# Fetching the values of an attention unit as one stripe instead of four patches

## The chip, the cores and the metric

The kernel runs on one core of a Trainium2 chip. The metric is the device time of one execution in microseconds (us), of which the median of several runs is given. The core's engines are TensorE (PE in the rows; PEld is its weight load), VectorE (DVE), ScalarE (ACT), GpSimd (POOL) and SyncE (SP). SP and ACT issue the transfers here, each on a queue of its own; the transfers are then moved by 16 DMA engines. In the rows, SPq and ACTq stand for what the instruction sequencers of SP and ACT do, issuing a transfer for instance.

## The reference, cut to what matters

Four layers work on an image of 4 x 32 x 32 x 32: a selective scan with four directions, a whitening of the channels, a channel attention over 2 x 2 cells, and a block with neighbourhood attention (4 heads of 8 channels, a window of 7 x 7 keys for each query) followed by an MLP. The change lies in the neighbourhood attention:

```
qkv = (x @ qkv_w + qkv_b).reshape(B, H, W, 3, nh, hd)
...
kwin = key[:, :, idx_i][:, :, :, :, idx_j]
vwin = val[:, :, idx_i][:, :, :, :, idx_j]
attn = jnp.einsum('nhijc,nhiajbc->nhijab', q, kwin)
...
attn = jax.nn.softmax(attn.reshape(B, nh, H, W, k * k), axis=-1)
out = jnp.einsum('nhijab,nhiajbc->nhijc', attn, vwin)
```

So each query needs the keys and the values of the 49 tokens around it, and what is fetched here are the values.

## The kernel before, in words

All is float32. The attention works on tiles of 4 x 4 queries. The windows of the 16 queries of a tile lie in one window of 10 x 10 tokens (KW = 10, NK = 100 keys). There are 8 x 8 tiles; four tiles side by side (TPG = 4) make a unit, and the 16 units (NU) are handled one after the other: unit u has the tile row u // 2 and the left or right half of it.

Each engine has its own instruction list, written out by hand in a loop over steps k, with semaphores between the engines. In step k, PE computes the scores of unit k (`scores`, L1297), turns the scores of unit k - 1 (`turn_scores`, L1312) and, in `weigh`, multiplies the weights of unit k - 2 with its values (L1331) and sums the weights (L1335). DVE adds the bias table (L873) and takes the row maxima (L882), POOL subtracts them (L365), ACT takes the exponentials (L572) and the inverse sums (L541, L543), DVE scales the result (L894).

The values of all tokens are computed by `values` (PE), copied to the tile `vt` by DVE (semaphore `s_vt`) and written by SP to `vrows` in the DRAM, in two halves (L320, semaphores `s_vrows`). The matmul of L1331 wants the 100 keys of a tile's window on 100 partitions. So each tile's 10 x 10 patch of tokens is fetched back from `vrows`, 100 rows of 128 floats (512 bytes, four images of 32 channels), by `fetch_window` (L304). SP fetches the patches 0 and 1 of every unit, ACT the patches 2 and 3. SP's 32 fetches stand one after the other behind the write of the second half; ACT's stand in its loop, six of them ahead of step 0's work and two in each later step. The patches lie in the parts of GC and ud that are free by then, with a place of its own for every unit, and the semaphore `s_win[u]` counts the four patches of a unit.

Around the first units ACT also scales the queries into `qbd` (L533), copies the second half of the keys out of PSUM (L555, semaphore `s_kc`), and copies the second half of the queries (L558). PE computes those second halves in the steps 1 (`keys(1, 7)`, L1258) and 2 (`queries(1, 7)`, L1253); `queries(1, 7)` waits for L555, since both use the PSUM bank 7.

Of the kernel before, what the change touches and what calls it, by code (L numbers as in the profile page):

```python
# [13 lines left out]
P = 128  # L14
NB, IMG, DM = 4, 32, 32
L = IMG * IMG
# [16 lines left out]
KW = QT + WIN - 1  # L33
NK = KW * KW
QN = QT * QT
TPG = 4
NU = NT * NT // TPG
SPAN = TPG * QN
CHUNK = 4 * SPAN
HID = 128  # L40
NEG = -1.0e30


W_CONV = [("winr", P), ("wtap", 3 * P), ("convb", 1), ("alog", ND)]
# [17 lines left out]
def win_base(t):  # L62

    return min(max(QT * t - WIN // 2, 0), IMG - KW)
# [23 lines left out]
def build(nc, xrows, wconv, wearly, wlate, consts, rpbx, vrows, out):  # L88
# [5 lines left out]
    with ExitStack() as ctx:  # L94
        def sb(name, shape):
            return ctx.enter_context(nc.sbuf_tensor(name, shape, F32))

        def sem(name):
            return ctx.enter_context(nc.semaphore(name))
# [4 lines left out]
        def bank(n, k=1, p0=0, p1=P):  # L104
            return ps[p0:p1, n * BANK:(n + k) * BANK]
# [17 lines left out]
        ud = sb("ud", [P, NB, L])  # L123
        zs = sb("zs", [P, 2, L])
        GC = sb("GC", [P, 2, NB, L])
# [78 lines left out]
        res = zs[:, 0, :]  # L204
        eps5 = sb("eps5", [P, 1])

        def vwin(u, j, b):

            rows_ = GC[:, 1] if u < NU // 2 else ud
            at = (u % (NU // 2)) * TPG * P + j * P + DM * b  # L210
            return rows_[0:NK, at // L, at % L:at % L + DM]


        s_wc, s_we, s_wl, s_cs = sem("s_wc"), sem("s_we"), sem("s_wl"), sem("s_cs")
# [38 lines left out]
        s_vrows = [sem(f"s_vrows{hf}") for hf in range(2)]  # L253
        s_win = [sem(f"s_win{u}") for u in range(NU)]

        s_S, s_add, s_max, s_sub = sem("s_S"), sem("s_add"), sem("s_max"), sem("s_sub")
        s_T2, s_pT, s_PV, s_lsum, s_rc, s_om = (sem("s_T2"), sem("s_pT"), sem("s_PV"), sem("s_lsum"), sem("s_rc"),
                                                sem("s_om"))
# [12 lines left out]

        AVB = ((6, 6), (7, 0))

        WIN_SP, WIN_ACT = (0, 1), (2, 3)

        PARTS = (slice(0, HALF), slice(HALF, 3 * HALF // 2), slice(3 * HALF // 2, L))
        CHUNKS = tuple(slice(c * CHUNK, (c + 1) * CHUNK) for c in range(4))

# [16 lines left out]

        image = vrows.rearrange("(h w) n -> h w n", w=IMG)

        def fetch_window(queue, u, j):

            ty, tx = u // 2, TPG * (u % 2) + j  # L300
            a, b = win_base(ty), win_base(tx)
            rows_ = GC[:, 1] if u < NU // 2 else ud
            at = (u % (NU // 2)) * TPG * P + j * P
            queue.dma_start(rows_[0:NK, at // L, at % L:at % L + P], image[a:a + KW, b:b + KW, :]).then_inc(s_win[u], 16)  # L304

        block = ctx.enter_context(nc.Block())

        @block.sync
        def _(sp_):
            sp_.dma_start(wc[:, :], wconv).then_inc(s_wc, 16)  # L310
            for b in range(NB):
                sp_.dma_start(xbuf[:, b * XR:(b + 1) * XR], xrows[:, b * XR:(b + 1) * XR]).then_inc(s_x[b], 16)
                if b == 1:
                    sp_.dma_start(we[:, :], wearly).then_inc(s_we, 16)
            sp_.dma_start(cs[:, :], consts).then_inc(s_cs, 16)
            sp_.dma_start(wl[:, :], wlate).then_inc(s_wl, 16)
            sp_.dma_start(bias[:, :, :, :].rearrange("p y s n -> p (y s n)"), rpbx).then_inc(s_rpb, 16)
            for hf in range(2):
                sp_.wait_ge(s_vt, hf + 1)
                sp_.dma_start(vrows.rearrange("(c p) n -> p c n", p=P)[:, 4 * hf:4 * hf + 4],  # L320
                              vt[:, 4 * hf:4 * hf + 4]).then_inc(s_vrows[hf], 16)
            for u in range(NU):
                if u in (0, 6):
                    sp_.wait_ge(s_vrows[u // 6], 16)
                for j in WIN_SP:
                    fetch_window(sp_, u, j)
            for n, cols in enumerate(PARTS):
                sp_.wait_ge(s_res, n + 1)
                sp_.dma_start(out[:, cols], res[:, cols]).then_inc(s_out, 16)
            sp_.wait_ge(s_out, 16 * len(PARTS))  # L330
# [38 lines left out]
        def _(act):  # L369
# [135 lines left out]
            def norm_squares(s, n, cols, centred):  # L505
                act.wait_ge(s["xc"], n + 1)
                return act.activation(sq[:, cols], centred, ACT.Square)

            def norm_scale(s, n, cols, var):

                act.wait_ge(s["var"], n + 1)
                act.activation(rstd[:, cols], var, ACT.Ln, bias=eps5[:, :]).then_inc(s["sd"], 1)
                act.wait_ge(s["sd"], n + 1)
                act.activation(rstd[:, cols], rstd[:, cols], ACT.Exp, scale=-0.5).then_inc(s["r"], 1)  # L514
# [7 lines left out]
            def queries_of(h, x0, x1):  # L522

                n = (x1 - x0) * QT
                src_ = bank(4)[:, x0 * QT:x0 * QT + n] if x1 <= 4 * QX else qt
                return (qbd[:, x0:x1, h, :], src_.rearrange("p (x q) -> p x q", q=QT))
# [9 lines left out]
            def inverse_sums(u):  # L536

                act.wait_ge(s_PV, u + 1)
                if u >= 2:
                    act.wait_ge(s_om, u - 1)  # L540
                act.activation(lsum[:, u % 2, :], bank(6)[:, 4 * SPAN:5 * SPAN], ACT.Ln).then_inc(s_lsum, 1)  # L541
                act.wait_ge(s_lsum, u + 1)
                act.activation(rc[:, u % 2, :], lsum[:, u % 2, :], ACT.Exp, scale=-1.0).then_inc(s_rc, 1)  # L543

            for k in range(NU + 2):
                u = k - 1
                if k in (0, 5):
                    act.wait_ge(s_vrows[k // 5], 16)
                for w_ in ((0, 1) if k == 0 else (k + 1,)):
                    if w_ < NU:  # L550
                        for j in WIN_ACT:
                            fetch_window(act, w_, j)
                if k == 1:
                    act.wait_ge(s_Kp, 2)
                    act.activation(kc[:, HALF:L], bank(7), ACT.Identity, bias=qkvb[:, 1:2]).then_inc(s_kc, 1)  # L555
                if k == 2:
                    act.wait_ge(s_Qp, 2)
                    act.activation(qt[:, :], bank(7), ACT.Identity, bias=qkvb[:, 0:1]).then_inc(s_qt, 1)  # L558
                for c in range(3):
                    if k == 4 * c + 8:  # L560
                        norm_squares(ln[1], c, CHUNKS[c], bank(7)[:, CHUNK:2 * CHUNK]).then_inc(ln[1]["sq"], 1)
                    if k == 4 * c + 9:
                        norm_scale(ln[1], c, CHUNKS[c], bank(7)[:, 0:CHUNK])
                if 2 <= k <= NU:
                    inverse_sums(k - 2)
                if 0 <= u < NU:
                    for ab in range(2):
                        n = 2 * u + ab
                        act.wait_ge(s_T2, n + 1)
                        if u >= 2:  # L570
                            act.wait_ge(s_PV, u - 1)
                        act.activation(pT[:, n % 4, :], bank(4 + ab, 1, 0, NK), ACT.Exp).then_inc(s_pT, 1)  # L572
                if 3 <= k < 7:
                    h = k - 3
                    act.wait_ge(s_qt, 1)
                    act.activation(*queries_of(h, 4 * QX, 8 * QX), ACT.Copy,
                                   scale=w("bhm", c0=h, c1=h + 1)).then_inc(s_qbd, 1)
# [346 lines left out]
        def _(pe):  # L924
# [391 lines left out]
            def weigh(u):  # L1316

                pe.wait_ge(s_pT, 2 * u + 2)
                pe.wait_ge(s_win[u], 16 * TPG)
                if u == 0:  # L1320
                    pe.wait_ge(s_vt, 1)
                if u >= 1:
                    pe.wait_ge(s_om, u)

                def weights(b):
                    n = (2 * u + b // 2) % 4
                    return pT[:, n, b % 2 * TPG * DI:(b % 2 + 1) * TPG * DI]

                for j in range(TPG):
                    for b in range(NB):  # L1330
                        mm(bank(6, 1, DM * b, DM * b + DM)[:, j * DI:(j + 1) * DI], vwin(u, j, b),  # L1331
                           weights(b)[:, j * DI:(j + 1) * DI], start=True, stop=True)
                for h in range(HEADS):
                    for b in range(NB):
                        last = mm(bank(6, 1, DM * b, DM * b + DM)[:, 4 * SPAN:5 * SPAN],  # L1335
                                  w("hones", 0, NK, DM * h, DM * h + DM),
                                  weights(b).rearrange("p (x h q) -> p h x q", h=HEADS, q=QT)[:, h],
                                  start=(h == 0), stop=(h == HEADS - 1))
                last.then_inc(s_PV, 1)
# [201 lines left out]
```

## Time and profile before

| what | value |
|---|---|
| median of three runs | 194.6 us (192.43 to 195.25) |
| the profiled execution's own time | 194.13 us |
| its span, first to last instruction | 192.3 us |
| PE busy | 173.9 us, 90% of the span |
| ACT busy | 113.4 us, 59% |
| DVE busy | 125.1 us, 65% |
| moved by DMA | 8.08 MB |
| mean granted clock of PE | 0.979 of full speed |

Busy shares count work, not the issuing of transfers: an ACT that issues transfers is idle in the busy rows, and the issuing stands under ACTq. The attention lies in the last part of the span, from about 118 us to 178 us; from 178 us on the rest of the MLP follows. The execution's own time is 1.83 us longer than the span.

### The profile page before, as it was taken

To read this page: it belongs to the slowest core of one execution; us is meant where nothing else is said; L and a number is where in the kernel's file an instruction comes from. 1 tells how busy PE (TensorE), PEld (TensorE's weight loads), DVE (VectorE), ACT (ScalarE), POOL (GpSimd) and SP (SyncE) were. 2 spreads that over 40 slices of the span, in tenths; PEclk is the share of its full clock that TensorE was granted. 3 is DMA by queue.
4 is the path that set the end of the run, shared out by engine and by line. 5 is a ranking of instruction groups with operands and counts; after the bars stand their busy time and mean duration, and the time that the engine had idled before them with its cause. 6 is when DMAs were issued, how large, how long until landed. Compare 5 with 4: busy or idle time off the path is not lost.

```text
span 192.3 us, 5349 instructions
## 1 busy us (share of the span) xinstructions
PE 173.9 (90%) x2304; PEld 98.5 (51%) x2304; DVE 125.1 (65%) x200; ACT 113.4 (59%) x179; POOL 41.1 (21%) x45
## 2 busy tenths in 40 slices
PE   7989997997799997999899987788999999999982
PEld 7423322321133325567286425477788787786720
DVE  1075989999999977732623524948658768753321
ACT  5269979999932543200475276465654636537892
POOL 2003421244400000000000000355554455433000
PEclk9999999699999999699999999999999999999998
DMA  6930000000000000000000001343333111100003
GB/s 200 349 163 0 0 3 0 0 0 0 2 2 3 0 0 0 0 0 3 0 0 0 3 0 55 103 115 95 107 93 107 36 37 39 32 18 3 3 0 109
DMA packets 9846, 8.08 MB, mean 42 GB/s; under 512 B 864, under 2 KB 8544, under 8 KB 9824
## 3 DMA queue, kind: packets, MB, share of 16 engines
q1 hardware_dynamic: 6304, 6.11, 9.8%
q10 hardware_dynamic: 3520, 1.64, 3.0%
q8 instruction: 18, 0.29, 0.6%
q14 instruction: 4, 0.03, 0.1%
HBM read 6.70 MB, written 1.05 MB: 40 GB/s over the span
## 4 chain that ended last, share of the span: by engine, by line
PE 60%; DVE 15%; ACT 12%; issue 8%; ACTq 3%; DVEq 0%
PE ps L930 6%; PE ps L936 6%; PE ps L1312 6%; PE ps L1331 5%; PE ps L1335 4%; DVE bt L632 4%; DVE xc L639 4%; PE ps L1349 3%; PE ps L993 3%; ACTq L304 3%; PE ps L1297 3%; PE ps L981 2%; PE ps L1204 2%; PE ps L948 2%; PE ps L1221 2%
## 5 line engine op out<-in xcount | busy, mean ns | idle before, releaser
L365 POOL TENSOR_TENSOR xbuf<-xbuf,nmx 128x400 f32<-128x400 f32 x32 | 27.0, 852 | 95.4 <-DVE nmx L882 94.7
L1046 PE MATMUL ps<-yb,cs 128*128 128x512 f32 x32 | 17.5, 673 | 0.8 <-DVE b L709 0.4
L882 DVE TENSOR_REDUCE nmx<-xbuf 128x4 f32<-128x400 f32 x32 | 17.7, 559 | 0.0
L873 DVE TENSOR_TENSOR xbuf<-ps,bias 128x400 f32<-128x400 f32 x32 | 16.8, 566 | 1.1 <-PE ps L1297 0.9
L1312 PE MATMUL ps<-cs,xbuf 128*100 128x128 f32 x128 | 17.4, 278 | 0.1
L572 ACT ACTIVATE xbuf<-ps 100x512 f32<-100x512 f32 x32 | 17.2, 589 | 0.2
L930 PE MATMUL ps<-cs 128*128 128x128 f32 (+1 forms) x50 | 16.4, 439 | 0.0
L993 PE MATMUL ps<-ud,we 64*64 64x512 f32 x80 | 12.9, 695 | 2.3 <-DVE yb L649 1.8
L1312 PEld LDWEIGHTS ps<-cs,xbuf 128*100 128x100 f32 x128 | 13.3, 128 | 2.3 <-POOL xbuf L365 0.9
L541 ACT ACTIVATE lsum<-ps 128x64 f32<-128x64 f32 x15 | 3.3, 221 | 16.7 <-PE ps L1335 16.7
L936 PE MATMUL ps<-xbuf,wkx 128*128 128x512 f32 x24 | 12.2, 656 | 0.0
L1046 PEld LDWEIGHTS ps<-yb,cs 128*128 128x128 f32 x32 | 5.7, 199 | 12.6 <-issue 9.9
L649 DVE TENSOR_TENSOR yb<-xc,ps 128x1024 f32<-128x1024 f32 x7 | 11.3, 1614 | 0.0
L1297 PE MATMUL ps<-yz,GC 32*64 32x100 f32 x512 | 9.6, 256 | 1.3 <-DVE xbuf L873 1.3
L1335 PE MATMUL ps<-xbuf,cs 100*32 100x64 f32 x512 | 10.5, 219 | 0.0
L842 DVE TENSOR_TENSOR xn<-ps,rstd 128x256 f32<-128x256 f32 (+1 forms) x6 | 3.1, 511 | 11.0 <-ACT rstd L514 11.0
L639 DVE TENSOR_TENSOR_SCAN xc<-dA,bt 128x1024 f32<-128x1024 f32 x4 | 9.8, 2455 | 0.0
L930 PEld LDWEIGHTS ps<-cs 128*128 128x128 f32 x50 | 7.6, 195 | 2.7 <-issue 2.1
L1335 PEld LDWEIGHTS ps<-xbuf,cs 100*32 100x32 f32 x512 | 8.6, 110 | 0.1
L338 POOL COPY GC<-GC 128x1024 f32<-128x1024 f32 x3 | 6.1, 2031 | 11.9 <-DVE bt L632 11.9
L1297 PEld LDWEIGHTS ps<-yz,GC 32*64 32x64 f32 x512 | 6.5, 130 | 4.1 <-issue 2.5
L379 ACT ACTIVATE ud<-ps,wc 64x512 f32<-64x512 f32 x8 | 5.5, 683 | 4.7 <-PE ps L936 4.5
(220 smaller groups left out, 329.8 us busy)
## 6 DMA issues: line engine op xcount, KB each, us to landing
xbuf<-xrows SPq DMA_DIRECT2D x4, 272.0 KB, 4.6
GC<-vrows ACTq DMA_DIRECT2D x16, 50.0 KB
GC<-vrows SPq DMA_DIRECT2D x16, 50.0 KB
ud<-vrows SPq DMA_DIRECT2D x16, 50.0 KB
ud<-vrows ACTq DMA_DIRECT2D x16, 50.0 KB
bias<-rpbx SPq DMA_DIRECT2D x1, 600.0 KB, 8.1
wl<-wlate SPq DMA_DIRECT2D x1, 566.5 KB, 7.3
cs<-consts SPq DMA_DIRECT2D x1, 538.0 KB, 6.3
```

The lines of the kernel that those rows point to most:

```text
L365: pool.tensor_tensor(s3, s3, nmx[:, n % 4, :].unsqueeze(2).to_broadcast([P, TPG, NK]), ALU.add).then_inc(s_sub, 1)
L572: act.activation(pT[:, n % 4, :], bank(4 + ab, 1, 0, NK), ACT.Exp).then_inc(s_pT, 1)
L639: dve.tensor_tensor_scan(xc[:, g % 2, :], decays[g % 4], bt[:, g % 2, :], 0.0, ALU.mult, ALU.add).then_inc(s_scan, 1)
L873: dve.tensor_tensor(sbS[:, n % 4, :].rearrange("p (b k) -> p b k", b=2), bank(2 * ab, 2).rearrange("p (b k) -> p b k", b=2)[:, :, 0:2 * NK ...
L882: dve.tensor_reduce(nmx[:, n % 4, :], sbS[:, n % 4, :].rearrange("p (m k) -> p m k", k=NK), AX.X, ALU.max, negate=True).then_inc(s_max, 1)
L930: mm(bank(n)[:, 0:cols], w("ident"), cs[:, 0:cols], start=True, stop=True)
L936: last = mm(bank(CONV[b]), wkx[:, kx, :], xr[:, b, :, kx:kx + IMG], start=(kx == 0), stop=(kx == 2))
L993: last = mm(bank(n + hf, 1, DI * d, DI * d + DI), w(name, DI * hf, DI * hf + DI), v, start=True, stop=True)
L1046: last = mm(bank(ACC[jp] + hf), w("ident"), yv[:, rows[hf], :], start=(g % ND == 0), stop=(g % ND == ND - 1), skip_group_check=True)
L1297: last = mm(bank(b, 1, DI * par, DI * par + DI)[:, s * NK:(s + 1) * NK], qbd[r, x0:x0 + QT].rearrange("p r h q -> p (r h q)"), window(kc, ...
L1312: last = pe.transpose(bank(4 + ab, 1, 0, NK)[:, m * P:(m + 1) * P], sbS[:, n % 4, m * NK:(m + 1) * NK], w("ident"))
L1335: last = mm(bank(6, 1, DM * b, DM * b + DM)[:, 4 * SPAN:5 * SPAN], w("hones", 0, NK, DM * h, DM * h + DM), weights(b).rearrange("p (x h q) ...
```

## The change

A unit's four tiles stand side by side, so their patches overlap: in the left half of a tile row they begin at the columns 0, 1, 5 and 9, in the right half at 13, 17, 21 and 22. After the change one transfer brings a stripe for each unit: for each of the 100 keys of the first tile's window, the ten tokens that begin at that key (1280 floats, 5120 bytes). The value row of the same key in another tile's window is then found on the same partition, up to nine tokens further on. All stripes are issued by SP. They use six slots, three in GC and three in ud; from unit 6 on, SP waits until `weigh` of the unit that last used the slot is done. ACT issues no transfers any more, and PE waits for one transfer per unit.

```
+SW = KW * P
...
+        def stripe(u):
+            rows_ = (GC[:, 1] if u % 6 < 3 else ud[:, :, :]).rearrange("p b n -> p (b n)")
+            return rows_[0:NK, u % 3 * SW:(u % 3 + 1) * SW]
...
-            at = (u % (NU // 2)) * TPG * P + j * P + DM * b
-            return rows_[0:NK, at // L, at % L:at % L + DM]
+            at = (win_base(TPG * (u % 2) + j) - win_base(TPG * (u % 2))) * P + DM * b
+            return stripe(u)[:, at:at + DM]
...
-            queue.dma_start(rows_[0:NK, at // L, at % L:at % L + P], image[a:a + KW, b:b + KW, :]).then_inc(s_win[u], 16)
+        def fetch_stripe(queue, u):
+            first = image[win_base(u // 2):win_base(u // 2) + KW, win_base(TPG * (u % 2)):, :]
+            src = bass.AP(first.tensor, first.offset, [[IMG * P, KW], [P, KW], [1, SW]])
+            queue.dma_start(stripe(u), src).then_inc(s_win[u], 16)
...
             for u in range(NU):
                 if u in (0, 6):
                     sp_.wait_ge(s_vrows[u // 6], 16)
-                for j in WIN_SP:
-                    fetch_window(sp_, u, j)
+                if u >= 6:
+                    sp_.wait_ge(s_PV, u - 5)
+                fetch_stripe(sp_, u)
...
-                if k in (0, 5):
-                    act.wait_ge(s_vrows[k // 5], 16)
-                for w_ in ((0, 1) if k == 0 else (k + 1,)):
-                    if w_ < NU:
-                        for j in WIN_ACT:
-                            fetch_window(act, w_, j)
...
-                pe.wait_ge(s_win[u], 16 * TPG)
+                pe.wait_ge(s_win[u], 16)
```

The first place where the order moves is ACT at the begin of its attention loop. Before:

```order
L533 ACTIVATE GC<-ps,qbm,cs 128x96x4 x4
L304 DMA GC<-vrows 100x1x128 x6
L555 ACTIVATE yz<-ps,qkvb 128x512
L572 ACTIVATE xbuf<-ps 100x512 x2
L304 DMA GC<-vrows 100x1x128 x2
L558 ACTIVATE yz<-ps,qkvb 128x512
```

And now (the line numbers shift by a few):

```order
L535 ACTIVATE GC<-ps,qbm,cs 128x96x4 x4
L551 ACTIVATE yz<-ps,qkvb 128x512
L568 ACTIVATE xbuf<-ps 100x512 x2
L554 ACTIVATE yz<-ps,qkvb 128x512
L543 ACTIVATE lsum<-ps 128x64
```

The six transfers between the queries' scaling and the keys' copy are gone, and so are the two behind the first exponentials.

The second place is SP behind the writes of the values. Now:

```order
L321 DMA vrows<-Fs 128x4x128 [waits s_vt] x2
L305 DMA GC<-vrows 100x1x1280 [waits s_vrows0]
L305 DMA GC<-vrows 100x1x1280 x2
L305 DMA ud<-vrows 100x1x1280 x3
L305 DMA GC<-vrows 100x1x1280 [waits s_PV,s_vrows1]
L305 DMA GC<-vrows 100x1x1280 [waits s_PV] x2
L305 DMA ud<-vrows 100x1x1280 [waits s_PV] x3
```

Here 32 transfers of 100 x 128 floats (16 into GC, 16 into ud, without a wait for `weigh`) became 16 of 100 x 1280, of which the first six go out together and each later one when its slot is free. The orders on PE, DVE and POOL stay as they were.

## Rows read from the trace of the kernel before

**Rows 1.** The page: the span, then PE's busy tenths in 40 slices.

```profile
span 192.3 us, 5349 instructions
PE   7989997997799997999899987788999999999982
```

**Rows 2.** Windows: per stretch, busy us of each engine (instructions), PE's clock, DMA.

```profile
core 0: us, PE busy (x) PEld busy (x) DVE busy (x) ACT busy (x) POOL busy (x), PEclk, DMA share, GB/s
126.00:130.00 4.00, 3.52 (x117) 3.02 (x111) 2.06 (x5) 3.24 (x8) 1.65 (x2) 1.00 0.36 103
130.00:140.00 10.00, 9.07 (x349) 7.43 (x333) 7.91 (x17) 6.45 (x16) 5.46 (x7) 1.00 0.36 103
140.00:150.00 10.00, 10.00 (x328) 8.23 (x326) 7.06 (x16) 5.47 (x15) 4.77 (x6) 1.00 0.34 96
```

**Rows 3.** Chain of waits from 113 us on: start, us, what; first its shares.

```profile
by line: PE ps L1312 14.1%; PE ps L1331 11.3%; PE ps L1335 9.9%; PE ps L1349 8.2%; ACTq L304 6.9%; PE ps L1297 6.6%; ACT GC L533 4.0%; ACT xbuf L572 3.8%; issue 3.0%; ACT yb L582 2.7%; PE ps L1253 2.6%; ACT bt L588 2.5%; ACT rstd L512 1.9%;
...
121.60 0.56 ACT GC L533
...
125.06 0.75 ACTq L304
...
125.86 0.70 ACT yz L555
...
126.60 1.16 PE ps L1253 x8
...
130.00 0.49 ACTq L304
...
130.53 0.65 PE ps L1331 x32
...
136.54 0.65 PE ps L1331 x32
137.19 0.70 PE ps L1335 x32
137.89 1.01 PE ps L1312 x8
```

**Rows 4.** Timeline around the first weigh: start, us, engine, line, [idle before <- releaser].

```profile
123.26 1.12 PE L1258 MATMUL ps<-xn,wqg 128*128 128x512 f32 x2
124.22 1.37 PE L1312 MATMUL ps<-cs,xbuf 128*100 128x128 f32 x8
125.52 0.60 PE L1297 MATMUL ps<-yz,GC 32*64 32x100 f32 x32
126.60 1.16 PE L1253 MATMUL ps<-xn,wqg 128*128 128x128 f32 x8 [0.48 <-ACT yz L555]
126.92 0.60 ACT L572 ACTIVATE xbuf<-ps 100x512 f32<-100x512 f32 x1
127.69 0.66 PE L1331 MATMUL ps<-xbuf,GC 100*32 100x64 f32 x32
```

**Rows 5.** Source view of L304, ACT's issues: duration ns min/median/max, first and last start.

```profile
L304 ACTq DMA_DIRECT2D GC<-vrows x16: 752/756/1320, 120.6 to 139.7; - x16
```

**Rows 6.** Timeline of SP; then the page's row on vrows (KB, us to landing).

```profile
121.64 0.38 SPq L320 DMA_DIRECT2D vrows<-Fs  x1
122.06 0.91 SPq L304 DMA_DIRECT2D GC<-vrows  x1
vrows<-Fs SPq DMA_DIRECT2D x2, 256.0 KB, 2.3
```

**Rows 7.** DMA queues (q1 SP, q10 ACT): packets, MB, share of 16 engines' span.

```profile
q1 hardware_dynamic: 6304, 6.11, 9.8%
q10 hardware_dynamic: 3520, 1.64, 3.0%
```

**Rows 8.** Source view of L1331, PE: duration ns min/median/max, first and last start.

```profile
L1331 PE MATMUL ps<-xbuf,GC x256: 218/219/244, 127.7 to 151.0; 100*32 100x64 f32 x128
L1331 PE MATMUL ps<-xbuf,ud x256: 218/219/244, 154.2 to 178.5; 100*32 100x64 f32 x128
```

More of the change, by code:

```diff
@@ L205, in build @@
         eps5 = sb("eps5", [P, 1])
+        def stripe(u):
+            rows_ = (GC[:, 1] if u % 6 < 3 else ud[:, :, :]).rearrange("p b n -> p (b n)")
+            return rows_[0:NK, u % 3 * SW:(u % 3 + 1) * SW]
         def vwin(u, j, b):
-            rows_ = GC[:, 1] if u < NU // 2 else ud
-            at = (u % (NU // 2)) * TPG * P + j * P + DM * b
-            return rows_[0:NK, at // L, at % L:at % L + DM]
+            at = (win_base(TPG * (u % 2) + j) - win_base(TPG * (u % 2))) * P + DM * b
+            return stripe(u)[:, at:at + DM]
         s_wc, s_we, s_wl, s_cs = sem("s_wc"), sem("s_we"), sem("s_wl"), sem("s_cs")
@@ L272, in build @@
         AVB = ((6, 6), (7, 0))
-        WIN_SP, WIN_ACT = (0, 1), (2, 3)
         PARTS = (slice(0, HALF), slice(HALF, 3 * HALF // 2), slice(3 * HALF // 2, L))
@@ L296, in build @@
         image = vrows.rearrange("(h w) n -> h w n", w=IMG)
[L298 to L303, printed above, removed]
-            queue.dma_start(rows_[0:NK, at // L, at % L:at % L + P], image[a:a + KW, b:b + KW, :]).then_inc(s_win[u], 16)
+        def fetch_stripe(queue, u):
+            first = image[win_base(u // 2):win_base(u // 2) + KW, win_base(TPG * (u % 2)):, :]
+            src = bass.AP(first.tensor, first.offset, [[IMG * P, KW], [P, KW], [1, SW]])
+            queue.dma_start(stripe(u), src).then_inc(s_win[u], 16)
         block = ctx.enter_context(nc.Block())
```

## The prediction

> **What bounds the kernel now.** I read the page first: PE is busy nearly everywhere, and the span is 192.3 us of an execution of 194.13 us [rows 1]. Then the windows, for the stretch in which the values are used: from 140 us PE has not a gap (10.00 of 10.00 us), between 126 and 140 us it has 0.48 and 0.93 us of gaps [rows 2]. So nothing that ScalarE or a transfer does after 140 us can be worth anything unless it comes so late that PE stops; what can be won lies ahead. Third the chain of waits [rows 3]. There the issuing of the patches by ScalarE stands with 6.9% of the stretch from 113 us on, a good 5 us. Its largest piece runs from the end of the queries' scaling (121.60 + 0.56 = 122.16) to the copy of the keys at 125.86: 3.7 us in which ScalarE only issues transfers, each taking about 0.76 us [rows 3, 5]. A reader who takes the chain's share for a gain would promise 5 us. The timeline says how long PE really stood still for it [rows 4]: PE did the second half of the keys (to 124.38), turned the scores of unit 0 (to 125.59), computed the scores of unit 2 (to 126.12), and only then waited, 0.48 us, for ScalarE's copy L555. All that work did not need ScalarE.
>
> **The change, part by part.**
>
> *ScalarE loses 32 issues.* The first six stand ahead of L555 in its order. Without them L555 can start when its input is there, at 123.26 + 1.12 = 124.38, and ends 0.70 later, at 125.08 instead of 126.56 [rows 3, 4]. The exponentials of unit 0 then wait for PE's turning of the scores (125.59) and, at about 0.6 us [rows 4] behind it, end near 126.2 instead of 126.92 + 0.60 = 127.52. PE can begin L1253 right after its scores, at 126.12 instead of 126.60. Its length stays, so `weigh` of unit 0 begins at 127.69 - 0.48 = 127.21, and by then the exponentials are done. This is **-0.48 us**, and it is all: PE's own work covers the other 1.0 us by which L555 gets earlier. From there on everything hangs on PE's list and moves with it.
>
> The other 26 issues, some 26 x 0.76 = 20 us of ScalarE's sequencer [rows 5], I cost at **nothing**. They stand behind a step's exponentials and ahead of the wait for PE's next sums. From 140 us PE has no gap that they could have made [rows 2]. Between 126 and 137 us PE does wait for ScalarE once a unit, and the chain puts 0.49 us of an issue right ahead of `weigh` at 130.53 [rows 3]. But in ScalarE's order that issue comes after the exponentials that PE waits for, so it runs beside them and not before them.
>
> Here the Trainium skill may be laid beside it: "DMA: Bandwidth & Descriptors", in the section on issuing engines, says that issuing from several engines saves only the sequencer's issue time, which is usually small relative to the transfer. By that sentence the sum would be 0; by the row of PE's wait it is 0.48, and the row decides, as six issues in a row were longer than the work that covered them.
>
> *SyncE issues 16 stripes instead of 32 patches.* Nothing stands behind them in its order but the output at the end. The one date that matters is that of stripe 0. The write of the second half is issued at 121.64 and lands 2.3 us later, at 123.94. The stripe's issue follows at 122.06 and takes, if it is like that of the patch, 0.91 us, to 122.97 [rows 6]. The stripe's rows stand behind that write in the same queue, so I let them move from 124.0 on.
>
> How long does a stripe move? It has 100 rows of 5120 bytes, 0.512 MB. ScalarE's queue shows how such a transfer is split: 3520 packets for 32 patches are 3200 rows and 320 more, ten a patch, which I read as one closing packet for each of ten engines [rows 7]. So I take ten of the 16 engines for a stripe too, with ten rows each, or 51.2 KB an engine. The rate of an engine comes from the queues. 16 engines over 192.3 us are 3077 engine-us. ScalarE's patches took 3.0% of it, 92 us for 1.64 MB: 17.8 KB per us. SyncE's queue took 9.8%, 302 us for 6.11 MB; without its own 32 patches, taken like ScalarE's, it is 4.47 MB in 209 us: 21.4 KB per us, mostly for rows of some KB [rows 7]. A stripe therefore takes 51.2 / 21.4 = **2.4 us**, as its long rows are nearest to the second rate; 2.9 us at the patches' rate; and 1.5 us if all 16 engines took part. Stripe 0 lands at 126.4 (125.5 to 126.9), ahead of 127.21. Stripe u lands at 124.0 + 2.4 (u + 1); its `weigh` comes at 130.53 - 0.48 = 130.05 for unit 1, 136.06 for unit 3 [rows 3], and near 177.4 for unit 15, whose last matmul started at 178.5 [rows 8], 0.65 us into its 32. That is later than the stripe in each case. The pause until a slot is free costs nothing, as it ends six units ahead. **Sum: 0.**
>
> *More bytes.* 3.28 MB of values become 8.19 MB. Could this slow the engines that read the tiles? L1331 takes 218/219/244 ns in the first half (about 100 GB/s moved) and the same to the nanosecond in the second [rows 2, 8]. **Nothing**, while the bound from above is the rival on late stripes, below.
>
> **Sum:** 194.13 - 0.48 = 193.65, which I round to **193.7 us**. The profiled execution lies 0.5 us under the median of the three runs, 194.6, and inside their spread, so the median of new runs may lie anywhere within about 1.4 us of it.
>
> **Rivals.**
>
> *A. The stripes come too slowly (slower).* A stripe may take longer than a unit. The decisive point is p, the time of one stripe. The first units are 3.0 us apart (130.53, then two units later 136.54 [rows 3]): above p = (136.06 - 124.0) / 4 = 3.0 us unit 3 waits, and above p = (177.4 - 124.0) / 16 = 3.34 us each further 0.1 us costs 1.6 us at the end. If two of the ten engines were often in each other's way and the stripe went at half of the patches' and long rows' mean rate, 19.6 / 2 = 9.8 KB per us, p would be 5.2 us and the end 124.0 + 83.2 - 177.4 = 29.8 us late: 193.65 + 29.8 = 223. With a mild form, p = 3.7 us, it is 5.8 us late: **199.5 us**. For it speaks that no row shows 5-KB rows on ten engines with the next transfers queued up behind. Against it speaks that the patches, into the same 100 partitions by ten engines, ran at 17.8 KB per us, not at half of the long rows' rate [rows 7]. Chance 0.08. By the Trainium skill ("SBUF — State Buffer", on the DMA port swizzle) partitions 32 apart, in groups of four, share one of 16 ports of some 27 GB/s; engines that write to partitions 10 and 40 at the same moment would halve each other's rate. Two sharing a port all the time would give 51.2 / 13.6 = 3.8 us, an estimate from that page, and about 201 us; the patches' rate does not show such a halving.
>
> *B. Stripe 0 alone comes late (no change).* If its issue is slower than the patch's, or its first rows start later, by 0.8 us and more, PE waits at 127.21 and the gain is gone: 194.1 us; with 2 us more, 195.5. For it: six stripes are queued at once, and if they were moved side by side rather than one after the other, the first would be late by several times 2.4 us. Against it: the write of the second half, with patches close behind it, still landed 2.3 us after its issue [rows 6]. Chance 0.10.
>
> *C. The chain's share is a real wait (faster).* If all of the 6.9% of the stretch of 80 us, 5.5 us, were on the path, the time would be 194.13 - 5.5 = **188.6 us**. For it: the chain says so. Against it: PE's gaps in 126 to 140 us, 1.4 us in all, could not hold it, and after 140 us there are none [rows 2]. Chance 0.04.
>
> **How the numbers follow.** The forecast (-0.5 us) gets 0.78, A 0.08, B 0.10, C 0.04. Two per cent, about what a measurement of this kernel can tell from no change, is 3.9 us. The forecast and B lie within it, A beyond 3.9 us for p above 3.6 us, C beyond on the other side. Faster 0.05, same 0.88, slower 0.07. For the range I take the forecast's 193.7 with the runs' own spread of 1.4 us on both sides and a little more on the upper side for B and a mild A: 191.9 to 196.2.
>
> **What would show it.** Right: the copy of the keys starts at about 124.4, PE's wait of 0.48 us ahead of L1253 is gone, `weigh` of unit 0 begins near 127.2 without a wait for a transfer, its matmuls keep 219 ns, PE is without gaps from 140 us on, and a stripe lands some 4 us after its issue when the queue is empty. Wrong: a PE wait at L1331 that a DMA ends, at unit 0 only (B) or growing from unit to unit (A); or a chain that is shorter by several us (C). The issue of a stripe taking much over 0.9 us would also break the date of stripe 0.

## The result, and the profile after

The changed kernel takes **198.77 us** (median of four runs, 197.88 to 199.33) against 194.22 us for the kernel before (median of four, 192.43 to 195.25). The ratio is 1.031, with a 95% interval of 1.026 to 1.035: slower, where a gain of half a microsecond was forecast. The profiled execution took 198.65 us, against 194.13 before. Executions of one kernel differ by 1 to 2% with the share of the time for which PE is granted its full clock, so a median is taken over all runs, and a ratio compares the fast ones with runs of the kernel before made beside them (medians 194.0 to 195.2 us).

The page of the changed kernel first: the span, the busy tenths of PE, what the DMA engines moved in 40 slices, and the queues (SP's q1, and q8, which brings instructions).

```profile
span 196.9 us, 5302 instructions
PE   7989988997799997999799876868999999999982
GB/s 199 397 100 0 0 3 0 0 0 0 2 2 3 0 0 0 0 0 3 0 0 0 0 3 71 185 205 244 258 254 167 124 164 135 5 3 3 3 0 107
q1 hardware_dynamic: 4544, 12.67, 18.7%
q8 instruction: 18, 0.29, 0.6%
```

PE has lost tenths in the slice from 128 to 133 us: a 6, where [rows 1] has eights from 125 to 135 us. The windows say how much, and show more behind it (PE alone: busy us and instructions, PE's clock, DMA share, GB/s):

```profile
126.00:130.00 4.00, 3.23 (x107) 1.00 0.63 205
130.00:140.00 10.00, 7.63 (x307) 1.00 0.65 237
140.00:150.00 10.00, 10.00 (x305) 1.00 0.64 240
150.00:160.00 10.00, 9.39 (x305) 1.00 0.45 140
160.00:170.00 10.00, 9.45 (x295) 1.00 0.36 106
```

Beside [rows 2] the traffic in 130 to 140 us has more than doubled (237 GB/s against 103), and PE has 2.37 us of gaps there where it had 0.93. It also has gaps from 150 us on, where before it was busy for 10.00 of 10.00 us up to 170. The clock is full, so it is no part of this. From `weigh` of unit 15 to the end both kernels need the same, 14.2 us, so the loss lies in the units. I measure it from here on by two dates in each trace: the start of `weigh(0)` and the time from there to the start of `weigh(15)`. They are 127.69 and 50.38 us before, 128.14 and 54.48 us now: 0.45 us lost ahead of the units and 4.10 us in them, together 4.55 of the 4.6 us by which the span has grown.

The timeline of PE shows where. L1327 is `weigh`'s product with the values (L1331 before), L1331 its sums, L1293 the scores, L1249 the second half of the queries (L1253 before); columns as in [rows 4].

```profile
126.21 1.16 PE L1249 MATMUL ps<-xn,wqg 128*128 128x128 f32 x8
128.14 0.65 PE L1327 MATMUL ps<-xbuf,GC 100*32 100x64 f32 x32 [0.77 <-issue]
...
132.33 0.65 PE L1327 MATMUL ps<-xbuf,GC 100*32 100x64 f32 x32 [1.55 <-DMA GC<-vrows]
...
135.17 0.54 PE L1327 MATMUL ps<-xbuf,GC 100*32 100x64 f32 x22 [0.21 <-ACT xbuf L568]
136.12 0.35 PE L1327 MATMUL ps<-xbuf,GC 100*32 100x64 f32 x9 [0.41 <-issue]
...
152.60 0.42 PE L1293 MATMUL ps<-yz,GC 32*64 32x100 f32 x12 [0.47 <-issue]
...
161.79 0.47 PE L1327 MATMUL ps<-xbuf,ud 100*32 100x64 f32 x18 [0.26 <-issue]
...
165.87 0.65 PE L1331 MATMUL ps<-xbuf,cs 100*32 100x64 f32 x30 [0.27 <-issue]
```

Three things are to be seen. L1249 no longer waits for ScalarE: the forecast gain is there. Two waits follow ahead of `weigh(0)` and `weigh(1)`, 0.77 and 1.55 us, and the second is put down to a stripe. But the others stand **in the middle of runs**: after 22 of 32 matmuls of one line, after 20 of 32, 13 of 32, 2 of 32. A program waits for a stripe ahead of the first matmul of `weigh`, never after its 22nd, and no semaphore is named there. That is no wait that the program wrote.

The matmuls themselves have kept their length (source view of L1327; duration ns min/median/max, first and last start), and SP's issue takes what a patch's took (0.75 us in the median of L305, as in [rows 5]):

```profile
L1327 PE MATMUL ps<-xbuf,GC x288: 216/219/244, 128.1 to 179.5; 100*32 100x64 f32 x144
```

The chain of waits (start, us, what) tells a plainer story, and a wrong one, as the experiments 3 and 10 show: one long transfer ahead of `weigh(1)`, which starts at 132.33.

```profile
123.17 8.62 DMA GC<-vrows
131.79 0.54 issue
```

### The profile page after: what moved, and what is told of

It reads as the page before. It is cut to its first block, busy times and chain, and to the rows that moved or that the text cites. A ratio compares the mean times of both kernels' runs of the same rounds, so it can differ in the third digit from the quotient of the medians.

```text
span 196.9 us, 5302 instructions
## 1 busy us (share of the span) xinstructions
PE 175.5 (89%) x2304; PEld 99.1 (50%) x2304; DVE 125.7 (64%) x200; ACT 114.7 (58%) x179; POOL 41.1 (21%) x45
## 2 busy tenths in 40 slices
DMA packets 4566, 12.99 MB, mean 66 GB/s; under 512 B 384, under 2 KB 1664, under 8 KB 4544
## 3 DMA queue, kind: packets, MB, share of 16 engines
q1 hardware_dynamic: 4544, 12.67, 18.7%
## 4 chain that ended last, share of the span: by engine, by line
PE 59%; DVE 17%; ACT 9%; issue 8%; DMA 4%; SPq 1%; DVEq 0%; ACTq 0%
PE ps L926 6%; PE ps L932 6%; PE ps L1308 6%; PE ps L1327 5%; DMA GC<-vrows 4%; DVE xc L635 4%; DVE bt L628 4%; PE ps L1331 4%; PE ps L1345 3%; PE ps L989 3%; PE ps L1293 3%; PE ps L977 2%; PE ps L1200 2%; PE ps L944 2%; PE ps L1217 2%
## 5 line engine op out<-in xcount | busy, mean ns | idle before, releaser
L1293 PE MATMUL ps<-yz,GC 32*64 32x100 f32 x512 | 10.0, 257 | 1.8 <-DVE xbuf L869 1.3
L1331 PE MATMUL ps<-xbuf,cs 100*32 100x64 f32 x512 | 11.2, 219 | 0.3 <-issue 0.3
L1331 PEld LDWEIGHTS ps<-xbuf,cs 100*32 100x32 f32 x512 | 8.9, 110 | 0.8 <-issue 0.8
L1327 PE MATMUL ps<-xbuf,GC 100*32 100x64 f32 x288 | 6.2, 222 | 3.4 <-DMA GC<-vrows 1.5
L1293 PEld LDWEIGHTS ps<-yz,GC 32*64 32x64 f32 x512 | 6.7, 130 | 4.8 <-issue 3.2
```

Of the source, the lines that this page charges most:

```text
L1293: last = mm(bank(b, 1, DI * par, DI * par + DI)[:, s * NK:(s + 1) * NK], qbd[r, x0:x0 + QT].rearrange("p r h q -> p (r h q)"), window(kc, ...
```

## The theory, and its rivals

Count matmuls between the mid-run gaps. From 132.33 to 136.12 there are 32 + 32 + 8 + 32 + 22 = 126; from 161.79 to 165.87 there are 127 (19 + 32 + 8 + 32 + 2 + 32 + 2). Each comes with a weight load, so that is 252 to 254 instructions and a few waits. The fetch queue q8 brings 0.29 MB in 18 packets, 16 KB each; from 129 to 175 us one comes every 3.7 to 5.1 us. 18 times 252 is 4536, close to the 4608 matmuls and weight loads that PE runs in all, so q8 can be PE's. **Theory T**: PE's own instructions come in blocks of 16 KB by a DMA; the 126 or 127 pairs are such a block; and a block comes late when the DMA engine that carries it has much of a stripe to move first. The Trainium skill says the first half ("Runtime: NRT & Kernel Launch", section "Instruction fetch mechanics"): blocks of 16 KiB, 256 instructions, which the sequencer fetches over its own DMA queue; the trace agrees with the 16 KB, and with the 256 as far as 252 to 254 and a few waits can. It goes on that crossing a block is "mostly hidden". Before the change the trace agrees, as PE has no gap from 140 to 170 us ([rows 2] show the first 10 us of them); after it, it does not.

Rivals: the stripes themselves are late (what the chain says); the new order of issues or the six slots make the waits; the traffic slows the engines' reads whatever they run; it is the form of the transfers (long rows, few of them), not the bytes.

I go by the time from `weigh(0)` to `weigh(15)` beside the medians, as it lies at full clock in every trace but that of experiment 3. Each is read from one trace. Kernels that fetch short patches alone come out between 50.4 and 51.8 us there, with single gaps of 0.2 to 0.4 us, so less than 1.5 us says nothing.

## The experiments

**1. The bytes away, all else kept.** Every stripe is cut to its first token: same issues, slots and waits, a tenth of the bytes. This kernel leaves out the fetch of the other nine tokens.

```diff
-src = bass.AP(first.tensor, first.offset, [[IMG * P, KW], [P, KW], [1, SW]])
-queue.dma_start(stripe(u), src)
+src = bass.AP(first.tensor, first.offset, [[IMG * P, KW], [P, KW], [1, P]])
+queue.dma_start(stripe(u)[:, 0:P], src)
```

> Leaves out nine of the ten tokens of every stripe: each of the 16 transfers fetches 100 rows of 512 bytes, with the same issues, slots and waits as the changed kernel (the values of the other tokens are whatever the slot holds). Theory T: the bytes of the stripes cost the time, in two ways: the first stripes land later than PE wants them, and the fetches of PE's own instruction list (queue q8, blocks of 16 KB) come late beside them, which makes gaps in the middle of PE's runs of matmuls. With a tenth of the bytes both go, and what is left is the predicted gain: 0.5 us under the kernel before, ratio 0.995 to 1.000. Rival S (SyncE's waits for a free slot and the change of the order cost the time): still near 1.03.

Measured: 193.45 us, ratio 0.988 [0.974, 1.003]; 50.70 us from `weigh(0)` to `weigh(15)`. The windows of PE:

```profile
130.00:140.00 10.00, 9.10 (x347) 1.00 0.09 24
150.00:160.00 10.00, 10.00 (x328) 1.00 0.07 20
160.00:170.00 10.00, 10.00 (x326) 1.00 0.04 9
```

The gaps from 150 us on are gone, and 130 to 140 is back at the 0.9 us of [rows 2]. Neither the order nor the slots cost anything; the bytes do.

**2. The bytes alone, in the kernel before.** Seven stripes into a tile that nobody reads then, beside units 8 to 15 of the kernel before. Nothing in the units waits for them.

```diff
+for u in range(9, NU):
+    sp_.wait_ge(s_PV, u - 5)
+    ...
+    src = bass.AP(first.tensor, first.offset, [[IMG * P, KW], [P, KW], [1, KW * P]])
+    sp_.dma_start(yb[0:NK]..., src).then_inc(s_idle, 16)
```

> The kernel before, with its 64 patches, and seven idle transfers of 100 rows of 5120 bytes that SyncE issues behind its patches, paced by the units 4 to 10, into a tile that nothing reads. No engine but ScalarE at the very end (long after they landed) waits for them. Theory T: the mere traffic delays the fetch of PE's instructions, so PE, which had no gap between 140 and 170 us, gets gaps of 0.1 to 0.5 us, one in about 126 matmuls, 1 to 2.5 us in all: ratio 1.005 to 1.013. Rival L (only waits for the landing of a stripe and for slots cost time): no gap, 1.00. Rival W (the writes of long rows slow PE's reads of the same memory): no gaps, but the matmuls of the weighing take longer than their median of 219 ns.

Measured: 200.45 us, ratio 1.023 [1.009, 1.037]; 55.98 us in the units, 5.6 more than before and over twice the 1 to 2.5 that were expected. A further 1.13 us lies behind them, where ScalarE waits for the last idle transfer, which is the test's own doing. The timeline of PE (L1340 is the product with the values, L1344 the sums):

```profile
153.65 0.65 PE L1340 MATMUL ps<-xbuf,ud 100*32 100x64 f32 x32 [0.97 <-issue]
...
159.09 0.47 PE L1340 MATMUL ps<-xbuf,ud 100*32 100x64 f32 x18 [1.35 <-issue]
...
164.27 0.65 PE L1344 MATMUL ps<-xbuf,cs 100*32 100x64 f32 x30 [1.37 <-issue]
```

The gaps stand ahead of the same instructions as in the changed kernel: 18 matmuls before the end of unit 9's product, 30 before the end of unit 10's sums. Transfers for which no instruction of the units waits stop PE, at places fixed by its program. The total rate is not what counts: in 160 to 170 us it was 114 GB/s, hardly more than the 96 to 103 of [rows 2], which made no such gap.

**3. The program of PE shifted.** If the gaps are borders of blocks, more matmuls ahead of the units must move them. `keep_warm` gets 28 more matmuls (2332 in all, not 2304), long before the units.

```diff
-            keep_warm(3, 2)
+            keep_warm(3, 16, 64)
```

> The changed kernel, with two idle warm-up matmuls of 512 columns, ahead of the attention, cut into sixteen of 64 columns: the same columns, but PE's list is longer by 14 matmuls there (28 of the trace's records). Theory T: the gaps in the middle of PE's runs stand at block borders of the list, so each moves by 28 records toward the front: the one behind the 22nd record of the weighing of unit 2 goes to the 26th of the scores ahead of it, the one behind the 20th record of the scores of unit 9 goes to the end of the weighing ahead of it. If the gap ahead of the weighing of unit 1 is the fetch as well, part of it moves into the scores ahead; if it is stripe 1 alone, it stays whole. Rivals L and W: the gaps stay where they are. Time within 0.5 us of the changed kernel, 1.02 to 1.035.

```profile
130.69 0.65 PE L1327 MATMUL ps<-xbuf,GC 100*32 100x64 f32 x32 [0.75 <-issue]
...
132.73 0.39 PE L1293 MATMUL ps<-yz,GC 32*64 32x100 f32 x4
134.64 0.59 PE L1293 MATMUL ps<-yz,GC 32*64 32x100 f32 x28 [1.51 <-issue]
135.16 1.00 PE L1327 MATMUL ps<-xbuf,GC 100*32 100x64 f32 x32
...
162.03 0.58 PE L1293 MATMUL ps<-yz,GC 32*64 32x100 f32 x26
165.19 0.39 PE L1293 MATMUL ps<-yz,GC 32*64 32x100 f32 x6 [2.59 <-issue]
```

The gap that stood ahead of `weigh(1)` now stands 28 matmuls earlier, behind the fourth of 32 scores, and `weigh(1)` at 135.16 follows with no wait. So the 8.62 us that the chain gives to a stripe were not what PE waited for: the block came later than the stripe. The gap that stood in `weigh(9)`, at 161.79, has moved too: it stands behind the 26th of 32 scores, 27 matmuls earlier, and is 2.59 us long, at full clock. The 0.75 us ahead of `weigh(0)` stayed in its place; that one is stripe 0. The two gaps that the expectation names, in `weigh(2)` and in the scores of unit 9, show nowhere in this trace. The time was missed as well: 200.63 and 204.31 us, where half a microsecond around 198.8 was expected. In the profiled run, the slower, PE fell to the lower of its two clock levels at 88, 135 and 166 us; the other run's clock was full, and why it is 1.9 us longer than the changed kernel stays open.

**4. The other half of the change alone.** SyncE issues everything and ScalarE nothing, but the tokens stay the four that are used, in three transfers a unit.

```diff
-                for j in WIN_SP:
-                    fetch_window(sp_, u, j)
+                for j, n in (((0, 2), (2, 1), (3, 1)), ((0, 1), (1, 1), (2, 2)))[u % 2]:
+                    fetch_window(sp_, u, j, n)
```

> The kernel before, with ScalarE's transfers gone and three transfers a unit by SyncE: the two tiles whose windows begin one column apart share one transfer of 100 rows of 1024 bytes, the other two keep their patches. 48 transfers, the bytes and the places of the kernel before, no waits for slots. The prediction's first term by itself: -0.48 us, as the copy of the keys needs no longer wait for six issues, with unit 0's values landing near 126.3 us, ahead of the weighing at 127.2. Ratio 0.995 to 1.000, PE's wait ahead of L1253 gone, no new gaps in 140 to 170 us. If the move of the issues to SyncE were itself the loss: above 1.01.

Measured: 193.95 us, ratio 1.000 [0.994, 1.007], 12 runs; 51.19 us in the units. In the windows of its PE the wait ahead of L1249 is gone (4.00 of 4.00 us busy, 3.52 in [rows 2]):

```profile
126.00:130.00 4.00, 4.00 (x116) 1.00 0.25 58
130.00:140.00 10.00, 9.15 (x347) 1.00 0.32 93
```

The 32 issues of ScalarE are worth no more than the half microsecond forecast, which drowns in the scatter.

**5 to 7. How the bytes lie on the engines.** The idle transfers of experiment 2 again, with the same number of bytes a row but other rows: 95 of them go to five engines, 96 to sixteen, and the same half megabyte in 1000 rows of 512 bytes stays on ten.

```diff
-src = ... [[IMG * P, KW], [P, KW], [1, KW * P]]     # 100 rows of 5120 B
+src = ... [[P, NK - 5], [1, KW * P]]                # five engines
+src = ... [[P, NK - 4], [1, KW * P]]                # sixteen engines
+src = ... [[P, NK], [P, KW], [1, P]]                # ten engines, 1000 rows
```

> As the kernel with idle transfers (the kernel before and seven idle transfers behind SyncE's patches, paced by the units 4 to 10), but each idle transfer has 95 rows of 5120 bytes, which can be shared evenly by five engines only: 19 rows an engine and 5 closing packets instead of 10. Theory T says that PE's fetch of instructions is late because the same one engine moves rows of the stripe. So the gaps of 1 us and more either vanish (the fetch runs on an engine that these transfers don't use) or grow, as that engine now has 19 rows of some 0.2 us, 3.8 us, ahead of the fetch instead of 2 us: gaps up to 3 us. Rival B (the total traffic, wherever it runs): the same gaps as with ten engines, 0.3 to 1.4 us, 4.2 us in all.

> As the kernel with idle transfers, but of 96 rows of 5120 bytes, which 16 engines share: 6 rows an engine instead of 10. By theory T1 (the fetch waits for what is queued on its engine) the wait falls to six tenths, 1.2 us instead of 2, and the gaps from 4.2 us in all to 1 or 2: ratio 1.005 to 1.012. By rival B (total traffic) nothing changes: 1.02.

> As the kernel with idle transfers, with the same bytes in each, but as 1000 rows of 512 bytes instead of 100 rows of 5120, on ten engines. Theory T1 (a fetch waits until the rows queued ahead of it on its engine are moved, whatever their length): 100 rows of 26 ns are 2.6 us an engine, so gaps as large as with long rows or larger, ratio 1.02 to 1.03. Theory T2 (engine and fetch take turns row by row, and it is the length of a row that counts): the gaps all but vanish, ratio 1.00 to 1.005.

The windows of PE in 150 to 160 us, in experiment 2 and then on sixteen engines:

```profile
150.00:160.00 10.00, 7.68 (x230) 1.00 0.41 124
150.00:160.00 10.00, 10.00 (x327) 1.00 0.62 179
```

The sixteen move more in this stretch than the ten (179 GB/s against 124) and PE has no gap, so the total rate is out as the cause.

Measured, the units first: 53.02 us on five engines, 51.69 on sixteen, 55.58 with short rows. The times are 205.29, 195.84 (ratio 1.011 [1.005, 1.017]) and 198.87 (1.020 [1.009, 1.031]); that of the five engines says little, as ScalarE's last wait there holds up the end. Short rows do not help: the gaps are 0.61, 1.63 and 1.09 us. The Trainium skill says that an engine alternates between its queues packet by packet, typically 9 to 17 descriptors ("DMA: Bandwidth & Descriptors", section "Queues, rings and completion order"). By that the fetch would get its turn after at most 17 rows of 512 bytes, an estimate of 0.4 us at 21.4 KB per us; the run does not bear it out, with gaps of up to 1.63 us. Sixteen engines, with 31 KB each instead of 51, cost 1.3 us in the units, within what the kernels scatter there. Five engines with 97 KB each cost less than ten with 51, which T as I had it would not give.

**8. Sixteen engines, as deep as the stripe.** This tells the depth on an engine from the number of engines: 96 rows of 8 KB, 49 KB on each of sixteen.

```diff
-src = ... [[P, NK - 4], [1, KW * P]]
+src = ... [[P, NK - 4], [1, 2 * L]]
```

> The kernel before, with seven idle transfers beside units 8 to 15 as in the two idle tests, each now 96 rows of 8 KB: sixteen engines with 49 KB apiece, where the ten-engine stripe has 51 KB on each of its ten and the first sixteen-engine test had 31 KB on each. The yardstick is the time from weigh(0)'s start to weigh(15)'s: 50.38 us before, 54.48 in the changed kernel, 55.98 with ten idle engines, 53.02 with five, 51.69 with sixteen at 31 KB. Theory T (what delays TensorE's instruction fetch is the depth of bytes queued on the engine that the fetch uses): the depth is that of the stripe again and every engine has it, so gaps as with ten engines or more, 55 to 57 us, time 198 to 201. Rival C (sixteen engines spread the load and so leave the fetch alone, whatever the depth): 51 to 52 us, time 194 to 196.

Measured: 201.79 us (198 to 201 expected), ratio 1.043 [1.033, 1.053]; 56.60 us in the units, the longest of the idle tests. The timeline of PE:

```profile
156.43 0.65 PE L1339 MATMUL ps<-xbuf,ud 100*32 100x64 f32 x32 [0.69 <-issue]
...
161.86 0.47 PE L1339 MATMUL ps<-xbuf,ud 100*32 100x64 f32 x18 [1.35 <-issue]
...
167.05 0.65 PE L1343 MATMUL ps<-xbuf,cs 100*32 100x64 f32 x30 [1.37 <-issue]
```

So spreading over sixteen engines does not help by itself; with more on each of them, the gaps are back. That it is the depth on an engine is argued from this: the rows grew as well, from 5 to 8 KB, and the five engines do not fit.

The packets of q8 show the delay itself, with the borders counted off, 126 matmuls to a block. In the kernel before, from `weigh(1)` on, a packet starts 0.3 to 1.6 us after PE took up the block before, moves for 0.9 to 1.4 us, and ends at least 1.3 us ahead of the next border. Ahead of the gaps of over half a microsecond here and in experiment 2 the packets moved for 0.9 to 1.4 us too, but started 1.8 to 3.1 us after that date, and PE went on 1.3 to 1.8 us after the packet's end. In the changed kernel, ahead of the 1.55 us at `weigh(1)`, the packet started 3.4 us after PE took up the block before. The block itself lasts 3.85 us of PE's time in the kernel before (from 154.25 to the 14th matmul of the run at 157.91, two of the places where the gaps stand). A late start, 1.1 us of moving and 1.5 us until PE goes on come to 4.4 to 5.7 us; what they exceed the block by is about the gap. The reserve was small from the first: in the kernel before, a packet's end lay only 1.3 to 1.45 us ahead of the border at five of the places, about what PE takes to go on when it waits, so a later start there becomes a gap.

**9. Long matmuls beside the same stripes.** Four idle stripes, issued from 97.8 to 112 us, where PE does some 70 matmuls in 10 us and not 330.

```diff
+for n in range(4):
+    sp_.wait_ge(s_qf, 1)
+    ...
+    sp_.dma_start(ud[0:NK]..., xrows[0:NK, 0:KW * P]).then_inc(s_idle, 16)
```

> The kernel before with four idle transfers of 100 rows of 5120 bytes (ten engines, 51 KB each, one behind the other) from about 93 us on, where TensorE runs matmuls of 256 and 512 columns, some 70 instructions in 10 us instead of some 330. Theory T (the transfers cost by delaying the fetch of instructions, and here a block of them lasts several times as long): nothing, 0 to 0.3 us, TensorE still 10.0 of 10.0 us busy from 100 to 110. Rival D (the traffic itself slows the engines or their reads, whatever they run): 7 percent of the stretch as in the changed kernel, 0.7 us or more in these 10 us, time 195.5 or more.

The stretch in two rows of the timeline, in the kernel before and then here:

```profile
97.59 3.72 PE L1204 MATMUL ps<-bt 128*128 128x256 f32 x16
110.81 1.13 PE L1233 MATMUL ps<-x,cs 128*128 128x512 f32 x2 [0.53 <-ACT x L503]
```

```profile
102.02 3.72 PE L1211 MATMUL ps<-bt 128*128 128x256 f32 x16
115.23 1.13 PE L1240 MATMUL ps<-x,cs 128*128 128x512 f32 x2 [0.52 <-ACT x L510]
```

From the one to the other it is 13.22 us before and 13.21 here, with 124 GB/s moved in 100 to 110 us, as much as in experiment 2. (In these 10 us PE is busy for 9.86; the 0.14 stand ahead of L1211, as they stand ahead of L1204 in the kernel before.) The traffic itself costs nothing, and the rival that it slows the engines falls. What it does to a fetch is not tested here: no packet of q8 moved beside the stripes (the nearest started at 90.02 and 121.85). The times of the two runs are 194.92 and 199.98 us, of which the second would suit the rival; but in it, the profiled one, PE ran at the lower clock level from 89 to 99 us, and fell to it some 10 us ahead of the first stripe's rows, so this is not the transfers' work.

**10. Stripe 0 earlier.** It is issued between the two writes of the values, as its rows lie in the first half.

```diff
+                if hf == 1:
+                    sp_.wait_ge(s_vrows[0], 16)
+                    fetch_stripe(sp_, 0)
                 sp_.wait_ge(s_vt, hf + 1)
```

> The changed kernel, with stripe 0 issued between the writes of the two halves of the values, some 1.4 us earlier (near 120.8 instead of 122.2), so that it neither stands behind the second write nor starts with its traffic. Its landing, 128.05 in the changed kernel, moves to about 126.5, ahead of the date at which PE wants it (127.4): PE's wait of 0.77 us ahead of the first weighing goes. The gap ahead of the weighing of unit 1, which the kernel with the shifted list showed to be the fetch of instructions, and the later gaps stay. 0.5 to 0.9 us under the changed kernel, ratio to the kernel before 1.024 to 1.03. If the whole loss of the first two units were the landing of stripes, 1.8 us under it: 1.02.

```profile
126.15 0.65 PE L1332 MATMUL ps<-xbuf,GC 100*32 100x64 f32 x32
...
130.72 0.65 PE L1332 MATMUL ps<-xbuf,GC 100*32 100x64 f32 x32 [1.93 <-issue]
```

`weigh(0)` now follows the queries without a wait, where the changed kernel waits 0.77 us, and 1.93 us are lost at the next border of a block instead of 1.55. Stripe 1 cannot be the reason: it landed at 128.48, before PE came to a stop at 128.79. The time is 199.03 us, ratio 1.030 [1.021, 1.038], as that of the change (1.031), where 0.5 to 0.9 us less was expected. What PE gained ahead of the block it gave back waiting for it.

**11. Short transfers for the first two units.** Stripes from unit 2 on.

```diff
+            if u < 2:
+                for j, n in (((0, 2), (2, 1), (3, 1)), ((0, 1), (1, 1), (2, 2)))[u % 2]:
+                    ...
+                return
```

> The changed kernel, whose first two units alone are fetched without the unused tokens (three short transfers each, as the kernel with pairs by SyncE has them); stripes from unit 2. Theory T: weigh(0) starts as before (127.7 to 128.1, no wait of 0.77), the 1.55 us ahead of weigh(1) are gone or under 0.4, and the gaps from unit 2 on stay, at least 1.5 us of them, so weigh(0) to weigh(15) 52 to 53.5 us and 195.5 to 197.5 in time. Rival B (the whole loss is made at the two first stripes, which are awaited with nothing else to do): weigh(0) to weigh(15) 50.4 to 51.2 us, time 193.5 to 194.5.

Measured: 197.44 us, ratio 1.020 [1.011, 1.030]: 1.3 us under the change in the median and within the expected range, but its interval overlaps that of the change [1.026, 1.035]. In the trace `weigh(0)` and `weigh(1)` wait for no transfer, as T said. But the units took 56.35 us, not 52 to 53.5: `weigh(2)` waits 1.37 us, for stripe 2 by its landing at 134.99, which SP issues only at 128.93, behind the six short ones. Gaps of 0.52 and 1.10 follow at borders, where the packets of q8 also moved for longer, up to 2.15 us. I had left SP's longer list out. Rival B, that the first two stripes make the whole loss, falls too.

**12. Fewer bytes.** Two transfers a unit, of two and of five tokens: seven tenths of the bytes, in eight slots.

```diff
+            for j, at, n in (((0, 0, 2), (2, 2, 5)), ((0, 0, 5), (2, 5, 2)))[u % 2]:
+                ...
+                queue.dma_start(stripe(u)[:, at * P:(at + n) * P], src).then_inc(s_win[u], 16)
```

> The changed kernel with two transfers a unit, of two and of five tokens a key, seven tokens in all instead of ten, in eight slots. 36 KB on each of ten engines a unit where the stripe has 51. Theory T (bytes ahead of the instruction fetch): part of the loss comes back, weigh(0) to weigh(15) 51.5 to 53.5 us (54.48 in the changed kernel, 51.19 with four tokens in three transfers), time 195.5 to 197.5. Rival A (the loss hangs on a transfer's size or on the count of transfers, not on the bytes a unit): either as before, 194, or as the change, 198.8.

Measured: 195.42 us, ratio 1.002 [0.995, 1.008], ten runs; 51.93 us in the units. The windows of PE:

```profile
130.00:140.00 10.00, 8.03 (x288) 1.00 0.65 234
150.00:160.00 10.00, 10.00 (x328) 1.00 0.27 77
```

While eight units' transfers are queued one behind the other, at 234 GB/s, PE still loses a microsecond more than before; from 140 us on it loses nothing. The time is just under the 195.5 to 197.5 that T said, and the ratio says no difference: with 10 and 26 KB on an engine by one transfer, hardly any of the cost of 51 is left. No version that I ran is faster than the kernel before beyond the scatter.

## Why the prediction was wrong, point by point

- **ScalarE's issues** (-0.48 us, the other 26 nothing): right. L1249 starts at 126.21, forecast 126.12, without the wait of [rows 4]; experiment 4 has the same with the old bytes. The chain's 5 us (rival C) were not there.
- **What SyncE issues, and the split**: right. The first issue took 0.90 us, forecast 0.91. Of SP's 4544 packets 2784 are not the values' (6304 less 32 x 110, [rows 7]), and the other 1760 are 16 x 110: ten engines.
- **The date of stripe 0** (126.4, at most 126.9): wrong. It landed at 128.05, and `weigh(0)` waited 0.77 us. The write ahead of it landed 2.3 us after its issue, as forecast. The term 2.4 us a stripe was mis-sized: stripe 0 landed 3.95 us behind the write, and stripe 1 another 3.74 us later. Only then did the stripes come 2.3 us and, while the first six were queued, 2.0 to 2.1 us apart, quicker than forecast. Why the first two were slow no run shows. This is rival B, but it is worth only part of the loss: 0.45 us net, and experiment 10 shows that its removal alone wins nothing.
- **"More bytes: nothing"**: wrong, and this is the step that failed. It asked whether the bytes slow the engines that read the tiles, and there it was right, to the nanosecond (219 ns in the median, as [rows 8]). It did not ask who else uses the DMA engines. PE's instructions do, 16 KB every 3.7 us or so, and with 51 KB of a stripe on an engine they came 0.3 to 1.6 us late at block after block. The gaps at borders shown above add up to 2.96 us (0.21 of it stood ahead of `weigh(1)` before, too), against 4.10 lost in the units; the rest is in pieces that the timeline marks with no wait, as the 0.92 us that the sums at 169.09 take instead of 0.63. Counted from each `weigh` to the next, seven of the fifteen steps have grown by over 0.1 us, by 4.30 us together, and a border lies in each of them; the other eight have shrunk by 0.20. That the bytes make it is shown by experiments 1 and 2, that it is the fetch by the places of the gaps in 2 and 3.
- **Rival A** gave 199.5 us for a mild form, close to the time measured, through a mechanism that is not there: its point was 3.0 us a stripe, and the later ones came 2.1 us apart. Stripe 1, which landed at 131.79, would have held `weigh(1)` for up to a microsecond had the block been in time; from unit 2 on no wait in the trace ends with a stripe. The date of 177.4 for unit 15 was read 0.2 us too early ([rows 8] give the start of the last matmul, 0.47 and not 0.65 us into the run), which changes nothing.

Open: which engines carry the fetch. Five engines with 97 KB each cost less (53.0 us) than ten with 51 KB (56.0); if the fetch changes its engine from block to block, five are hit less often, but no run shows that. Nor is it shown what sets the moment at which a fetch is issued, whether its late start is a wait on an engine, as Theory T has it, or one ahead of it, or why half a megabyte in short rows delays it as much as in long ones.

## What to carry to other kernels

An instruction stream is a DMA client too: where an engine runs hundreds of small instructions in 10 us, count the bytes that a transfer puts on one DMA engine, not only the mean rate, before transfers are made fewer by fetching more than is used. Gaps in the middle of a run of equal instructions, put down to "issue" and about 126 matmuls apart, are its mark; shift the list by a few instructions and see whether they move. And before a long transfer in the chain is believed, look whether the instruction that it ends at begins a block.

## What the hardware showed that I had not expected

- A fetch of 16 KB kept PE waiting up to 2.59 us beside stripes with 51 KB an engine (experiment 3), and 1.63 us beside the same bytes in rows of 512.
- In no trace does PE take up a block sooner than 1.2 us after the end of its packet, and in the kernel before it is 1.3 to 1.45 us at five borders: the fetch was almost late without any stripe.
- The step is steep: seven transfers with 31 KB on each of sixteen engines cost 1.3 us in the units, which is within the scatter, with 49 KB 6.2 us.
- The first two of the queued stripes are slow: stripe 0 landed 3.95 us behind the write ahead of it and stripe 1 3.74 us later, the next ones 2.0 to 2.3 us apart.
